# Scores from stacked high and low parts in 32-row tiles, in a four-layer transformer-like residual chain

## Chip, core and metric

One NeuronCore of a Trainium2 chip runs the whole program. The metric is the device time in microseconds of one execution. The kernel before takes 665.44 us, the median of three runs (665.05 to 665.44).

## What is computed

32 sequences of 128 tokens with 128 channels pass four residual layers, `x = x + layer(x)`. Layer 0 is a LoRA with one of four languages per sequence. Layer 1 is attention with 16 heads of width 8, in which each token of a second input attends to the keys of `x` and to itself:

```python
q = (query @ Wq + bq).reshape(b, l2, H, DH).transpose(0, 2, 1, 3)
k = (key @ Wk + bk).reshape(b, l1 + l2, H, DH).transpose(0, 2, 1, 3)
score_prev = jnp.einsum('bhqd,bhkd->bhqk', q, k[:, :, :l1]) * SCALE
score_self = (q * k[:, :, l1:]).sum(-1, keepdims=True) * SCALE
score_prev = jnp.where(mask[:, None, None, :], score_prev, -jnp.inf)
weights = jax.nn.softmax(jnp.concatenate([score_prev, score_self], -1), axis=-1)
```

Layers 2 and 3 are mixtures of dense blocks (`relu(x @ wi) @ wo` with 512 hidden channels): experts picked by the sequence's label, shared blocks for all, and a gate that is a softmax of a small network of the first token's outputs.

## The kernel before

Four sequences are a group, eight groups are the loop. Everything stands transposed: 128 channels on the partitions, 4 x 128 tokens along the free dimension. The work of layers 2 and 3 of one group is cut into 32 units (`f1` is the product with wi and `f2` that with wo; units 0 to 3 and 12 to 19 belong to experts, the others to shared blocks). The attention of the next group is written by hand into the gaps between those units. The lists `START`, `SECOND`, `STEADY` and `LAST` (lines 118 to 171) are this order: a step at 9.5 stands after unit 9's f1 and unit 8's f2. `a` is the group under way, `p` the next one, `f` and `l` the ones before. Every engine walks through the same list and issues only its own part of each step; semaphores tie the engines together. A wait therefore holds up all that stands behind it on its engine.

fp32 products that are shared by all sequences are made of three fp32r passes: a tile is split into a high part (a copy rounded to fp32r, on ACT) and a low part (the rest, on DVE or POOL), and `hi_passes` and `lo_pass` (lines 651 to 658) add hi x hi, lo x hi and hi x lo. Other products are plain fp32, for which the trace shows two matmul records each.

The steps of attention that matter here, with their lines:
- `proj` (696, 1043, 1314): keys, k_self and q from x1 and s2, evacuated by ACT with their bias; DVE fills padded keys, then makes `k_heads`: four copies of keys, each multiplied by a mask that leaves one head of each 32-row block (L1331). `q_heads` (L1339) is the same for q.
- `S` (732): scores with queries on the partitions, for the maximum. For each of four row blocks g one fp32 matmul of 32 rows x 512 columns, `q[rows, b]` against `k_heads[rows, :, b, :]`: the mask lets one matmul serve four heads (L741). `M` (1342) takes the maximum on DVE, in two halves.
- `mexp`, `mt`, `m_heads`: the maxima are spread, turned and multiplied into four masked tiles.
- `E` (814): the scores turned, `keys[rows, b]` against `q_heads[rows, :, b, :]` (L826), with the negative maximum added by a second matmul (L833); `X` (1070) is the exponential, `AV` (836) the product with v in four column tiles (L850).

`START` holds the first group, with paths of its own (`half`, `first_e`, `pair_t`, `first_wo`) and the setup: the constants are loaded on ACT's queue, of which `const[:, 0:512]` and the labels share the semaphore `tables_in`; DVE's `natural` waits for it to make `perm`, needed by `biases`. The shared weights arrive in parts of the ring and of `outs` and are split once (`high_w`, `split_w`). The ring has six tiles of 512 KB for the experts' weights, which SP refills when a unit has freed one (`refill`, line 546).

Of the kernel before, what the change touches and what calls it, by code (L numbers as in the profile page):

```python
# [112 lines left out]
def heads(step, name):  # L113
# [4 lines left out]
START = [a("load"), a("consts"), a("load_s"), *[a("warm", k) for k in range(7)], a("lora1"), *[a("warm", k) for k in range(3)],  # L118
         a("stage"), a("natural"), a("lora2"), a("split_s"), a("masks"), a("low_w", 0), a("split_x"), a("ones"), a("biases"),
         a("low_w", 1), a("pad"), a("proj"), a("first_k"), a("late_masks"), a("proj_v", 0), a("proj_v", 1), p("load"),  # L120
         a("half", 0), a("half", 1), a("self"), *heads(a, "first_q"), a("half", 2), a("half", 3), a("M", 0), a("half", 4), a("M", 1), a("half", 5), *[a("warm_v", k) for k in range(6)], a("high_w", 0), a("high_w", 1),
         a("M", 2), a("M", 3), a("pair_exp", 0), a("pair_t", 0), a("half", 7), a("M", 4), a("pair_max", 0), a("half", 6),
         a("M", 5), *[a("pair_heads", jj) for jj in range(J)], a("E_first", 0), a("M", 7), a("M", 6),
         a("pair_exp", 1), a("X", 0), a("weights"), a("split_w", 0), a("split_w", 1), a("E_first", 1), a("pair_t", 1),
         a("pair_max", 1), a("self_sub"), a("X", 1), a("AV", 0), *[a("pair_heads", J + jj) for jj in range(J)],
# [7 lines left out]
    {0: [f("split2")], 1.5: [a("lora2"), a("split_s")], 2: [a("split_x")], 2.5: [a("proj"), p("load")],  # L133
     3.5: [f("high_w", 2)], 4: [a("self")], 4.5: [f("split_w", 2)], 5: [a("S", 0), a("M", 0)], 5.5: [a("M", 1)], 6.5: [a("q_heads", 0), a("q_heads", 1)],
     7: [f("high_w", 3)], 7.5: [f("split_w", 3)], 8: [a("S", 1), a("M", 2)], 8.5: [a("M", 3)], 9.5: [a("q_heads", 2), a("q_heads", 3)],
     11: [f("hid", 0), a("proj_v", 0), f("logit", 0), a("S", 2), f("soft", 0), a("proj_v", 1), f("mix2"), a("M", 4)],
     12.5: [a("M", 5)], 12.75: [f("high_w", 4)], 14: [a("S", 3), f("split3"), a("M", 6), f("split_w", 4)], 14.5: [a("M", 7)],
     15: [a("mexp")], 15.5: [a("mt")], 16: [*heads(a, "m_heads"), a("self_sub")],
     16.75: [a("self_w")], 17: [a("E", 0), a("X", 0)], 17.5: [a("X", 1)],
# [4 lines left out]
     27.5: [p("lora2"), p("split_s")], 28: [p("split_x")], 28.5: [p("proj"), p("proj_v", 0), p("proj_v", 1)],  # L144
     29.5: [p("q_heads", 0)], 30: [p("self"), p("q_heads", 1)], 30.5: [p("q_heads", 2)], 31: [p("q_heads", 3)],
     31.5: [p("S", 0), p("M", 0)]}), started=2)

STEADY = among_units(join(
    {0: [f("split2"), a("M", 1)], 0.5: [a("S", 1), a("M", 2)], 1: [a("M", 3)], 1.5: [l("hid", 1), a("S", 2), a("M", 4)],
     2: [l("logit", 1), a("M", 5), l("soft", 1)],  # L150
     3.5: [a("S", 3), a("M", 6), l("mix3", 0)], 4.5: [a("M", 7), l("mix3", 1)], 5.5: [a("mexp"), l("mix3", 2)],
# [22 lines left out]
def cond_resid_kernel(nc, xT, sT, lens, labels, langs, loraA, loraBe, wqkvo, vecs, shared, experts2,  # L174
# [8 lines left out]
    with ExitStack() as ctx:  # L183
# [77 lines left out]
        v_self = sb("v_self", [P, NB, P])  # L261
        s_self = s2
        v_sb = sb("v_sb", [P, NB, P])
        k_heads = sb("k_heads", [P, J, NB, P])
        q_heads = sb("q_heads", [P, J, NB, P])
        m_heads = sb("m_heads", [P, J, NB, P], F32R)
        vpad = sb("vpad", [P, NB, G, J, J * DH])
# [220 lines left out]
        def run(handlers, engine):  # L488
# [4 lines left out]
            for t in range(2, groups):  # L493
                walk(handlers, STEADY, t)
# [1088 lines left out]
```

## Time and profile before

| | before |
|---|---|
| median of 3 runs | 665.44 us |
| profiled execution | 664.25 us |
| its span, first to last instruction | 662.4 us |
| TensorE matmul busy | 632.2 us (95%) |
| DVE, ACT, POOL busy | 398.2, 335.9, 137.6 us |
| mean granted TensorE clock | 0.99 |
| HBM read, written | 58.26, 2.10 MB |

Busy times are sums over the instructions of one engine. Register, branch, semaphore and DMA-issuing instructions are not counted as busy. Matmuls are pipelined, so records of matmuls that follow each other overlap: what a step occupies is read from its start to the start of the next. PE is TensorE, PEld its weight loads. An fp32 matmul shows as two records. SPq and ACTq are the DMA issues of SyncE and of ACT.

### The profile page before, as it was taken

The numbers are of one execution on the slowest core, as the hardware profiler recorded it, in microseconds if no ns is written. First come the engines' busy times: TensorE is split into PE (matmuls) and PEld (weight loads), VectorE is DVE, ScalarE is ACT, GpSimd is POOL, SyncE is SP. The second block draws the span as 40 slices with busy tenths as digits, with TensorE's granted clock in tenths as the row PEclk, the third lists the DMA queues.
The fourth block names the chain that finished last, engine by engine and source line by source line (L and its number), as shares of the span: only waits on it lengthen the run. The fifth ranks groups of instructions, "written<-read, shape, count | busy, mean of one in ns | idle before, by whom it ended". The sixth has DMA issues, their size and how long they took to land.

```text
span 662.4 us, 12454 instructions
## 1 busy us (share of the span) xinstructions
PE 632.2 (95%) x4652; PEld 474.6 (72%) x4652; DVE 398.2 (60%) x834; ACT 335.9 (51%) x540; POOL 137.6 (21%) x199
## 2 busy tenths in 40 slices
PE   7779989999999999999999999999999999999996
PEld 5346576576787768777687767877687775979785
DVE  5887744874567637665466745676376664542425
ACT  3735465437535374544736375353745447354442
POOL 2211020037002330026002070023400260006000
PEclk8979999999999999999999999999999999999999
DMA  7045043013170313404062141703135040614200
GB/s 273 12 165 152 25 132 123 18 33 127 43 230 0 100 60 125 148 0 137 23 211 62 33 127 44 228 1 100 61 116 157 1 129 15 199 57 135 71 3 17
DMA packets 20147, 61.16 MB, mean 92 GB/s; under 512 B 3380, under 2 KB 3832, under 8 KB 20088
## 3 DMA queue, kind: packets, MB, share of 16 engines
q1 hardware_dynamic: 19224, 60.05, 28.4%
q8 instruction: 38, 0.62, 0.4%
q10 hardware_dynamic: 864, 0.32, 0.2%
q14 instruction: 21, 0.17, 0.1%
HBM read 58.26 MB, written 2.10 MB: 91 GB/s over the span
## 4 chain that ended last, share of the span: by engine, by line
PE 80%; DVE 10%; ACT 7%; issue 3%; DMA 1%; ACTq 0%; POOL 0%; DVEq 0%
PE banks L900 14%; PE banks L933 13%; PE banks L653 13%; PE banks L658 12%; PE banks L654 11%; PE banks L741 4%; PE banks L826 2%; PE banks L850 2%; PE banks L955 2%; ACT m_heads L1081 2%; DVE m_nat L1348 1%; DVE x L1459 1%; ACT h_hi L1135 1%; ACT probs L1076 1%; PE banks L730 1%
## 5 line engine op out<-in xcount | busy, mean ns | idle before, releaser
L1413 DVE SCALAR_TENSOR_TENSOR h_lo<-banks,h_hi 128x512 fp32r<-128x512 f32 x160 | 110.4, 690 | 132.1 <-ACT h_hi L1135 131.9
L1135 ACT ACTIVATE h_hi<-banks 128x512 fp32r<-128x512 f32 x160 | 95.7, 598 | 107.7 <-PE banks L658 103.7
L900 PEld LDWEIGHTS banks<-x,ring 128*128 128x128 f32 x768 | 94.6, 194 | 27.7 <-issue 11.6
L900 PE MATMUL banks<-x,ring 128*128 128x128 f32 x768 | 104.9, 282 | 7.1 <-DVE x L1459 5.5
L933 PE MATMUL banks<-h_ex,ring 128*128 128x128 f32 x768 | 103.6, 278 | 0.0
L933 PEld LDWEIGHTS banks<-h_ex,ring 128*128 128x128 f32 x768 | 94.5, 192 | 6.2 <-ACT h_ex L1132 2.1
L1348 DVE TENSOR_REDUCE m_nat<-banks 128x8 f32<-128x1024 f32 x64 | 76.6, 1218 | 27.1 <-PE banks L741 25.6
L1132 ACT ACTIVATE h_ex<-banks,wab_g 128x512 f32<-128x512 f32 x64 | 44.1, 689 | 76.2 <-PE banks L900 76.1
L1076 ACT ACTIVATE probs<-banks 128x1024 f32<-128x1024 f32 x64 | 63.7, 1027 | 26.5 <-PE banks L833 25.3
L653 PE MATMUL banks<-x_hi,sh_hi 128*128 128x512 f32 (+1 forms) x168 | 74.1, 441 | 0.0
L653 PE MATMUL banks<-h_hi,sh_hi 128*128 128x512 f32 x160 | 70.0, 438 | 0.4
L658 PE MATMUL banks<-h_lo,sh_hi 128*128 128x512 f32 x160 | 65.4, 409 | 2.0 <-DVE h_lo L1413 1.8
L658 PE MATMUL banks<-x_lo,sh_hi 128*128 128x512 f32 (+1 forms) x168 | 65.0, 387 | 0.0
L654 PE MATMUL banks<-x_hi,sh_lo 128*128 128x512 f32 (+1 forms) x168 | 64.8, 386 | 0.0
L654 PE MATMUL banks<-h_hi,sh_lo 128*128 128x512 f32 x160 | 62.7, 392 | 0.0
L653 PEld LDWEIGHTS banks<-h_hi,sh_hi 128*128 128x128 f32 x160 | 30.0, 187 | 27.4 <-ACT h_hi L1135 11.0
L628 POOL TENSOR_TENSOR kf<-s,k_self 128x256 f32<-128x256 f32 x16 | 11.7, 729 | 163.0 <-DVE k_self L1396 163.0
L1135 ACT ACTIVATE h_ex<-banks 128x512 f32<-128x512 f32 x32 | 19.1, 597 | 50.9 <-PE banks L900 50.9
L1149 ACT ACTIVATE outs<-banks 128x512 f32<-128x512 f32 x54 | 32.2, 597 | 22.6 <-PE banks L658 16.9
L590 POOL TENSOR_TENSOR vpad<-v_sb,mask_g 128x128 f32<-128x128 f32 x32 | 16.1, 504 | 131.4 <-ACT v_sb L1061 131.4
L653 PEld LDWEIGHTS banks<-x_hi,sh_hi 128*128 128x128 f32 x168 | 31.7, 189 | 16.3 <-issue 8.9
L658 PEld LDWEIGHTS banks<-h_lo,sh_hi 128*128 128x128 f32 x160 | 30.0, 188 | 17.2 <-DVE h_lo L1413 11.4
(185 smaller groups left out, 915.3 us busy)
## 6 DMA issues: line engine op xcount, KB each, us to landing
ring<-experts SPq DMA_DIRECT2D x96, 512.0 KB, 4.0
x<-xT SPq DMA_DIRECT2D x8, 256.0 KB, 2.8
s<-sT SPq DMA_DIRECT2D x8, 256.0 KB, 3.9
out<-x SPq DMA_DIRECT2D x7, 256.0 KB, 2.0
ring<-shared SPq DMA_DIRECT2D x3, 512.0 KB, 6.3
outs<-shared SPq DMA_DIRECT2D x2, 512.0 KB, 8.2
wraw<-wqkvo SPq DMA_DIRECT2D x1, 256.0 KB, 5.0
const<-consts ACTq DMA_DIRECT2D x1, 256.0 KB, 4.4
```

The source lines that it names most:

```text
L653: nc.tensor.matmul(out_ap, a_hi, b_hi, start=start, stop=False)
L654: nc.tensor.matmul(out_ap, a_lo, b_hi, start=False, stop=False)
L658: return nc.tensor.matmul(out_ap, a_hi, b_lo, start=False, stop=stop)
L741: last = nc.tensor.matmul(scores(i, b)[:, g], q[rows, b], k_heads[rows, :, b, :], start=True, stop=True)
L900: last = nc.tensor.matmul(bank[:, cc * P:cc * P + P], ring[:, n % RING, cc * P:cc * P + P], src, start=True, stop=True)
L933: last = nc.tensor.matmul(bank[:, c * P:c * P + P], ring[:, n % RING, F + cc * P:F + cc * P + P], h_ex[:, u % 2, cc], start=(cc == 0 and o ...
L1076: nc.scalar.activation(probs[:, b % 3, two].rearrange("p g j t -> p g (j t)"), exp_banks(i, k), ACT.Exp).then_inc(act_exp, 1)
L1132: nc.scalar.activation(dst, bank_h[u % 2], ACT.Relu, scale=wab_g[:, o - SUMMED, c:c + 1]).then_inc(act_unit, 1)
L1135: nc.scalar.activation(dst, bank_h[u % 2], ACT.Relu).then_inc(act_unit, 1)
L1149: nc.scalar.activation(outs[:, TILE[o]].rearrange("p b t -> p (b t)"), out_bank(j, o), ACT.Copy).then_inc(act_out, 1)
L1348: nc.vector.tensor_reduce(m_nat[:, b, heads], scores(i, b)[:, 2 * half:2 * half + 2].rearrange("p g (j t) -> p (g j) t", j=J), AXX, ALU.ma ...
L1413: nc.vector.scalar_tensor_tensor(h_lo[:, u % 2], bank_h[u % 2], 0.0, h_hi[:, u % 2].bitcast(F32), ALU.max, ALU.subtract).then_inc(dve_lo, 1)
```

## The change

- For all groups but the first, keys and q are split into a high part (ACT, into x1_hi and s2_hi) and a low part (DVE, into x1_lo and s2_lo). SP writes the four tiles to DRAM (`save`) and reads them back (`stack`) as `k_stack` and `q_stack`, in which a 32-row block holds, for one head, k's rows as high, low, high, low and q's as high, high, low, low.
- `S` and the first half of `E` are then sixteen fp32r matmuls of 32 rows x 128 columns, one for each head, in place of four fp32 matmuls. `k_heads` and `q_heads` are made for the first group only, and lie in the ring tiles 1 to 4.
- The steps move: the projections stand at 23.5 instead of 24.5, in the second group S(0) at 8 instead of 5, and the third group's S(0) moves from 31.5 to 0.5 of the next round (`FIRST_SCORES`).
- The first group: const has its own semaphore, `perm` is a step of its own, q is evacuated ahead of k_self, there are more filler matmuls (`warm`), ring tiles 1 to 4 are fetched later, and the second shared weight is staged in `outs`.
- The gate: the weights of experts are made with five DVE operations instead of ten; the copy `wab_g` moves from `mix2` to `hid`.

```diff
+    {0: [f("split2")], 1.5: [a("lora2"), a("split_s")], 2: [a("split_x")], 2.5: [a("proj"), a("proj_v", 0), p("load")],
+     3: [a("k_high"), a("q_high"), a("k_low"), a("q_low")], 4: [a("self"), a("save")], 4.5: [f("high_w", 2)], 5: [f("split_w", 2)],
+     5.5: [a("stack"), f("high_w", 3)], 6: [f("split_w", 3)], 8: [a("S", 0), a("M", 0)], 8.5: [a("M", 1)],
...
-     21.5: [p("lora2")], 22: [p("split_s")], 22.5: [p("split_x")], 24.5: [p("proj"), p("proj_v", 0), p("proj_v", 1)],
-     27: [p("self")], 28: [p("q_heads", 0)], 28.5: [p("q_heads", 1)], 29: [p("q_heads", 2)], 29.5: [p("q_heads", 3)],
-     30: [p("S", 0), p("M", 0)]}))
+     20.5: [p("lora2")], 21: [p("split_s")], 21.5: [p("split_x")], 23.5: [p("proj"), p("proj_v", 0), p("proj_v", 1)],
+     24.5: [p("k_high"), p("q_high")], 25: [p("k_low"), p("q_low"), p("save")], 26: [p("self"), p("stack")],
+     30: [p("S", 0), p("M", 0)]}
...
-        TABLES = [(const[:, 0:4 * P], consts[:, 0:4 * P]), (ints[:, 1], labels)]
+        TABLES = [(ints[:, 1], labels)]
...
+        SAVES, K_STACKS, Q_STACKS = 2 * G * 16, G * 16, 2 * G * 16
+        def blocks(parts):
+            cells = parts.rearrange("j s d g b t -> (j s d g b t)")[0:2 * P * NB * P]
+            return cells.rearrange("(g r d j n) -> g r d j n", g=G, r=2, d=DH, j=J)
...
+            def save_part(tile, parts, part, s):
+                for g in range(G):
+                    rows = slice(J * DH * g, J * DH * (g + 1))
+                    sp.dma_start(blocks(parts)[g, part].rearrange("d j n -> j d n"),
+                                 tile[rows].rearrange("p b t -> p (b t)").bitcast(F32)).then_inc(s, 16)
+            def save(i, _):
+                wait(sp, k_stacked, K_STACKS * (i - 1))
+                wait(sp, act_k_hi, i)
+                save_part(x1_hi, k_parts, 0, k_saved)
+                wait(sp, dve_k_lo, i)
+                save_part(x1_lo, k_parts, 1, k_saved)
+                wait(sp, q_stacked, Q_STACKS * (i - 1))
+                wait(sp, act_q_hi, i)
+                save_part(s2_hi, q_parts, 0, q_saved)
+                wait(sp, dve_q_lo, i)
+                save_part(s2_lo, q_parts, 1, q_saved)
+            def stack(i, _):
+                wait(sp, pe_st, 4 * i + 1)
+                wait(sp, k_saved, SAVES * i)
+                for g in range(G):
+                    rows = slice(J * DH * g, J * DH * (g + 1))
+                    both = blocks(k_parts)[g].rearrange("r d j n -> (r d) (j n)").unsqueeze(0)
+                    sp.dma_start(k_stack[rows].rearrange("p j b t -> p (j b t)").bitcast(F32),
+                                 both.broadcast_to([2, 2 * DH, J * NB * P])).then_inc(k_stacked, 16)
+                wait(sp, q_saved, SAVES * i)
+                for g in range(G):
+                    for part in range(2):
+                        row = J * DH * g + 2 * DH * part
+                        one = blocks(q_parts)[g, part].rearrange("d j n -> d (j n)").unsqueeze(0)
+                        sp.dma_start(q_stack[row:row + 2 * DH].rearrange("p j b t -> p (j b t)").bitcast(F32),
+                                     one.broadcast_to([2, DH, J * NB * P])).then_inc(q_stacked, 16)
...
             def S(i, b):
                 if b == 0:
-                    wait(pe, dve_k_heads, i + 1)
+                    wait(pe, k_stacked, K_STACKS * i)
+                    wait(pe, q_stacked, Q_STACKS * i)
...
-                for g in range(G):
-                    rows = slice(J * DH * g, J * DH * (g + 1))
-                    last = nc.tensor.matmul(scores(i, b)[:, g], q[rows, b], k_heads[rows, :, b, :], start=True, stop=True)
+                for jj in range(J):
+                    for g in range(G):
+                        rows = slice(J * DH * g, J * DH * (g + 1))
+                        last = nc.tensor.matmul(bank_a[g][:, jj * P:jj * P + P], q_stack[rows, jj, b], k_stack[rows, jj, b],
+                                                start=(jj == 0), stop=(jj == J - 1), skip_group_check=True)
...
-                for jj in range(J if i else J // 2):
-                    last = nc.vector.tensor_scalar(flat(k_heads[:, jj]), flat(keys), head_mask[:, jj:jj + 1], None, ALU.mult)
-                last.then_inc(dve_k_heads, 1)
+                for jj in range(0 if i else J // 2):
...
+            def k_low(i, _):
+                wait(dve, act_k_hi, i)
+                wait(dve, pe_proj, 5 * i + 1)
+                low(x1_lo[:], keys[:], x1_hi[:]).then_inc(dve_k_lo, 1)
```

## Rows read from the trace of the kernel before

**Rows 1.** The page: TensorE's busy time; the chain that ended last, by engine.
```profile
PE 632.2 (95%) x4652; PEld 474.6 (72%) x4652; DVE 398.2 (60%) x834; ACT 335.9 (51%) x540; POOL 137.6 (21%) x199
...
PE 80%; DVE 10%; ACT 7%; issue 3%; DMA 1%; ACTq 0%; POOL 0%; DVEq 0%
```

**Rows 2.** Groups by line and shape: busy us, mean ns of one, idle before.
```profile
L741 PE MATMUL banks<-k_heads,q 32*128 32x512 f32 x224 | 31.9, 640 | 1.0 <-DVE m_nat L1348 1.0
L826 PE MATMUL banks<-q_heads,keys 32*128 32x512 f32 x224 | 31.9, 640 | 0.0
...
L1339 DVE TENSOR_SCALAR q_heads<-q,head_mask 128x512 f32<-128x512 f32 x28 | 12.7, 491 | 0.0
L1331 DVE TENSOR_SCALAR k_heads<-keys,head_mask 128x512 f32<-128x512 f32 x30 | 12.6, 482 | 0.3
L1181 DVE TENSOR_TENSOR x_lo<-x,x_hi 128x512 fp32r<-128x512 f32 x16 | 11.0, 685 | 4.0 <-ACT x_hi L1000 4.0
```

**Rows 3.** Order of time, steady group: start us, us, engine, line, operation, count.
```profile
251.37 2.05 PE L900 MATMUL banks<-x,ring 128*128 128x128 f32 x16 [0.77 <-DVE x L1459]
...
255.35 1.08 PE L850 MATMUL banks<-probs,vpad 128*32 128x128 f32 x32
256.36 1.16 PE L933 MATMUL banks<-h_ex,ring 128*128 128x128 f32 x8
...
299.33 1.14 PE L741 MATMUL banks<-k_heads,q 32*128 32x512 f32 x8
300.40 1.16 PE L900 MATMUL banks<-x,ring 128*128 128x128 f32 x8
...
314.18 1.14 PE L826 MATMUL banks<-q_heads,keys 32*128 32x512 f32 x8
314.74 0.81 PE L833 MATMUL banks<-m_heads,ones 32*128 32x512 f32 x4
...
315.60 0.50 PE L653 MATMUL banks<-h_hi,sh_hi 128*128 128x512 f32 x1
```

**Rows 4.** The same view, from the projections to the first score step.
```profile
277.81 0.40 PE L653 MATMUL banks<-x_hi,w_hi 128*128 128x512 f32 x1
...
279.79 0.91 DVE L1325 COPY_PREDICATED keys<-pad_key,k_first 128x128 f32<-128x128 uint8 x4
...
281.25 0.39 PE L725 MATMUL banks<-wraw,x 128*128 128x128 f32 x2
...
288.06 0.60 ACT L1149 ACTIVATE outs<-banks 128x512 f32<-128x512 f32 x1
...
290.01 1.14 PE L741 MATMUL banks<-k_heads,q 32*128 32x512 f32 x8
```

**Rows 5.** DMA issues: count, KB each, median us from issue to landing.
```profile
lora_be<-loraBe SPq DMA_DIRECT2D x1, 34.0 KB
lora_a<-loraA SPq DMA_DIRECT2D x1, 32.0 KB, 2.8
```

**Rows 6.** Busy us by stretch; the last three columns: PEclk, DMA share, GB/s.
```profile
256.00:257.00 1.00, 1.00 (x21) 0.80 (x14) 1.00 (x2) 0.15 (x1) 0.00 (x0) 1.00 0.90 356
...
41.60:48.40 6.80, 4.71 (x18) 3.99 (x19) 4.85 (x11) 0.60 (x1) 1.45 (x2) 0.50 0.02 6
```

**Rows 7.** Order of time, SyncE's queue: start us, us of the issue.
```profile
313.35 0.35 SPq L561 DMA_DIRECT2D out<-x  x1
313.74 0.43 SPq L540 DMA_DIRECT2D x<-xT  x1
```

**Rows 8.** The chain that ended last, in order of time, first group: start us, us.
```profile
3.10 5.83 DMA ints<-labels
...
36.47 0.24 DVE wab L1268
...
44.91 3.72 PE banks L900 x16
```

More of the change, by code:

```diff
@@ L115, in heads @@
     return [step(name, jj) for jj in range(J)]
[L118 to L125, printed above, removed]
+START = [a("load"), a("consts"), a("load_s"), *[a("warm", k) for k in range(7)], a("lora1"), *[a("warm", k) for k in range(7)],
+         a("stage"), a("natural"), a("lora2"), a("warm"), a("perm"), a("split_s"), a("masks"), a("low_w", 0), a("split_x"), a("ones"),
+         a("biases"), a("low_w", 1), a("pad"), a("proj"), a("first_k"), a("late_masks"), a("proj_v", 0), a("proj_v", 1), p("load"),
+         a("half", 0), a("half", 1), a("self"), *heads(a, "first_q"), a("half", 2), a("half", 3), a("M", 0), a("half", 4),
+         a("M", 1), a("half", 5), *[a("warm_v", k) for k in range(6)],
+         a("M", 2), a("M", 3), a("pair_exp", 0), a("pair_t", 0), a("high_w", 0), a("half", 7), a("M", 4), a("pair_max", 0),
+         a("half", 6), a("M", 5), *[a("pair_heads", jj) for jj in range(J)], a("high_w", 1), a("E_first", 0), a("M", 7), a("M", 6),
+         a("X", 0), a("pair_exp", 1), a("weights"), a("split_w", 0), a("E_first", 1), a("pair_t", 1),
+         a("pair_max", 1), a("self_sub"), a("X", 1), a("AV", 0), *[a("pair_heads", J + jj) for jj in range(J)], a("split_w", 1),
          a("weights_sum"), a("X", 2), a("X", 3), a("E_first", 2), a("self_w"), a("AV", 1), a("X", 4),
@@ L819, in E_keys @@
                 if b == 0:
-                    wait(pe, dve_q_heads, J * i)
                     wait(pe, dve_max, 8 * (i + 1))
@@ L823, in E_keys @@
                     wait(pe, act_exp, 8 * i + 2 * b)
-                for g in range(G):
-                    rows = slice(J * DH * g, J * DH * (g + 1))
-                    nc.tensor.matmul(bank_a[g], keys[rows, b], q_heads[rows, :, b, :], start=True, stop=False)
+                for jj in range(J):
+                    for g in range(G):
+                        rows = slice(J * DH * g, J * DH * (g + 1))
+                        nc.tensor.matmul(bank_a[g][:, jj * P:jj * P + P], k_stack[rows, jj, b], q_stack[rows, jj, b],
+                                         start=(jj == 0), stop=False, skip_group_check=True)
             def E_max(i, b):
@@ L832, in E_max @@
                     rows = slice(J * DH * g, J * DH * (g + 1))
-                    last = nc.tensor.matmul(bank_a[g], ones[rows], m_heads[rows, :, b, :], start=False, stop=True)
+                    last = nc.tensor.matmul(bank_a[g], ones[rows], m_heads[rows, :, b, :], start=False, stop=True,
+                                            skip_group_check=True)
                 last.then_inc(pe_st, 1)
@@ L1090, in pair_heads, with k_high, q_high @@
                                      scale=max_mask[:, jj:jj + 1]).then_inc(act_m_heads, 1)
+            def k_high(i, _):
+                wait(act, dve_keys, i + 1)
+                wait(act, pe_proj, 5 * i + 1)
+                high(x1_hi[:], keys[:]).then_inc(act_k_hi, 1)
+            def q_high(i, _):
+                wait(act, act_proj, 5 * i + 3)
+                wait(act, pe_proj, 5 * i + 4)
+                high(s2_hi[:], q[:]).then_inc(act_q_hi, 1)
             def first_q(i, jj):
-                nc.scalar.activation(flat(q_heads[:, jj]), flat(q), ACT.Copy,
+                nc.scalar.activation(q_heads[:, jj].rearrange("p b t -> p (b t)"), flat(q), ACT.Copy,
                                      scale=head_mask[:, jj:jj + 1]).then_inc(act_first_q, 1)
@@ L1417, in hid @@
             def hid(j, layer):
+                if layer == 0 and not ahead(j):
+                    nc.vector.tensor_copy(wab_g[:], wab[:, :, bass.ds(j * NB, NB)]).then_inc(dve_wab, 1)
                 wait(dve, pe_hid, 2 * j + layer + 1)
```

119 lines of the change are left out of this document (75 added, 44 removed).

## The prediction

> **What bounds the kernel now.** I read the page first: TensorE is busy for 632.2 of 662.4 us, and the chain that ended last runs 80% through it [rows 1]. DVE (60%), ACT (51%) and POOL (21%) have slack. So in the steady groups a microsecond less on TensorE is a microsecond less in the end, and a microsecond in which TensorE stands still is one more. Then the groups of instructions by line, for how many matmul records the scores make and what one lasts [rows 2]; the order of time in a steady group, for what a step occupies from its start to the next one's start [rows 3] and for the road from the projections to the first score step [rows 4]; the DMA issues and their landings [rows 5], the busy share of the DMA engines in a stretch [rows 6], and what SyncE needs to issue one transfer [rows 7]. The last rows are for the first group [rows 8]. The profiled execution took 664.25 us, 1.2 under the median of 665.44; the sum is made on it and 1.2 are added at the end.
>
> **Part 1, the scores on TensorE (gain).** A score step S of one sequence is four fp32 matmuls of 32 rows and 512 columns, two records each: it starts at 299.33 and the next matmul at 300.40, so 1.07 us. An E step takes 314.18 to 315.60, 1.42 us, of which the first half is the same work [rows 3]. 224 records at each of L741 and L826 are 28 + 28 steps (seven groups of four; the first group has lines of its own and keeps them) [rows 2]. The change makes each of these 56 halves into sixteen fp32r matmuls of 128 columns, one pass instead of four, each with its own weights. No row shows fp32r at 32 rows and 128 columns. From below: the four fp32r matmuls of L833, which stream as many columns per row tile, add 1.42 - 1.07 = 0.35 us. From above: 1.07, no gain at all. The nearest row is L850: 32 records of 128 columns in four tiles, started at 255.35 with the next matmul at 256.36, so 0.032 us a pair and 0.50 for sixteen [rows 3]. I take 0.50: the gain is 56 x 0.57 = 32 us (ends 0 and 40).
> A rule speaks against this. In the profile sixteen full-array matmul records with their own loads pass in 2.05 us, 0.128 each [rows 3], so the loads lie almost wholly under the matmuls although all use the same rows. The Trainium skill (TensorE: Matmul & The Clock Gate, "LDWEIGHTS (loading the stationary operand)" and "Part 3: Packing small matmuls — row/col tiling") has a load cost its 128 columns over 1.2, about 107 ns, and overlap only with matmuls of other row groups. By that rule an estimate for the four loads and four matmuls of one row tile is 0.64 us and the gain 24 us; the trace does not agree with it, and the sum goes by the row.
>
> **Part 2, DVE and ACT (no gain).** Removed on DVE: 28 masked copies of keys (482 ns) and 28 of q (491 ns) [rows 2], 27 us in all; added: 14 subtractions at 685 ns, 9.6 us. ACT gets 14 more copies of 512 columns. Both engines have slack, and what hides them is TensorE's own work; the masked copies were not what S waited for (keys are ready at 280.7, S starts at 290.01 [rows 4]). Taken at 0. What they cost if that cover goes: k_high and q_high stand in ACT's order behind the evacuation of unit 23, and that delays the saves below.
>
> **Part 3, the round trip through DRAM (cost).** Each group now issues on SP sixteen saves (64 KB each) and twelve loads (four of 256 KB for k, eight of 128 KB for q), 1 MB out and 2 MB in, and S(0) waits for all of it. Behind that wait stands everything in TensorE's order. On SP the saves and their waits stand ahead of the store and of the next group's refills; those come at unit 2, after S(0), and cost nothing more.
> *The time that covers it.* Before, the first projection matmul starts at 277.81 and S(0) at 290.01: 12.2 us [rows 4]. The projections move one unit earlier (24.5 to 23.5), S(0) stays at unit 30; one shared unit is six passes, some 1.4 us. TensorE would reach S(0) 13.6, say 14 us after the projections start.
> *The time at which the saves can begin.* ACT's copy of unit 23's output stands ahead of k_high: the projections hold TensorE for 3.8 us (277.81 to 281.64 [rows 4]) and f1(24) and f2(23), six passes, for 1.4 more, so unit 23's sum is ready at 5.2 us, and copy and k_high take 0.6 each (288.06 shows such a copy [rows 4]): k_high is done at about 6.5 us, q_low at 8.
> *Over how many DMA engines.* This is what decides, and the bounds are far apart. The stretch from 256 to 257 us, with loads of 128 rows, moved 356 GB/s at a share of 0.90: 356 / (16 x 0.90) = 24.7 GB/s per engine [rows 6]. If all sixteen carry these transfers, 3 MB take 8 us and SP's issuing is the slower part: 28 issues at 0.35 to 0.43 us, 0.40 on average [rows 7], are 11.2 us. If each transfer is split only over its outermost count, the saves (outermost count 4 in DRAM, j) go over four engines, and the loads (outermost count 2, the repetition) over two. The nearest row is the only transfer in which the outermost count is not 128: lora_be, 68 rows. Alone of all issues it has no landing time, where lora_a beside it with 32 KB has one [rows 5]; the profile gives one only when sixteen engines report. So a count that sixteen does not divide is not spread over sixteen engines; 68 allows four. I take two engines for the loads and four for the saves, always the same ones (were they others each time, the case would be near rival B).
> The Trainium skill (DMA: Bandwidth & Descriptors, "Why a DMA increments its semaphore by 16 and not by 1") states it outright: the largest k up to 16 that divides both sides' slowest dimension, and on this path the lowest-numbered k engines. By that rule the estimate is the same; the trace agrees as far as the missing landing goes, and no row shows a count of two.
> *The sum.* Saves: 1.05 MB / (4 x 24.7 GB/s) = 10.6 us, from 7.5 (first bytes about 1 us after k_high) to 18.1. K: 1.05 MB / (2 x 24.7) = 21.2 us, to 39.3. Q: 21.2 us on the same two engines, to 60.5, landed at 61. TensorE is there at 14: it stands for 47 us. With all SP work and saves hidden and 8 KB pieces a little faster, 40 us; with loads of experts in the way, 52. Seven groups: 7 x 47 = 329 us (280 to 364). The second group (projections at 2.5, S(0) at 8) and the third (28.5, and 0.5 of the next) have about as much cover, within 3 us.
>
> **Part 4, TensorE's clock.** After the standstill in the first group the granted clock is 0.50, the lower of its two levels (1.2 instead of 2.4 GHz), for 6.8 us [rows 6], and sixteen expert matmul records take 3.72 us [rows 8] instead of 2.05 [rows 3]. Seven resumptions at about 2 us: 14 us (0 to 24).
>
> **Part 5, first group and gate (gain).** The transposition constant no longer waits for the labels, which end a wait of 5.83 us [rows 8] of which perm and, behind it on DVE, x1 need only the first part (0.3 to 0.5 us); q's evacuation comes ahead of k_self's; the ten small DVE operations of wab become five (0.24 us for one [rows 8]); more fillers hold the clock. The half-clock stretch could give back at most half of its 6.8 us. I take 4 us (0 to 8). The later fetches of ring tiles 1 to 4 are covered, since their first use is after the first group's attention.
>
> **The sum.** 664.25 - 32 - 4 + 329 + 14 = 971; with 1.2 for the median 972 us.
>
> **Rivals.**
> - A (forecast), transfers on two and four engines: 972 us, own range 900 to 1015.
> - B, sixteen engines carry them and SP's issuing sets the time: 6.5 + 11.2 + about 2.4 for the last landing = 20.1 against 14, so 6 us a group. 665.4 - 36 + 7 x 6 + up to 14 for the clock: 671 to 685, say 676 (655 to 700 with the ends of part 1). For it: large transfers all land in 2 to 4 us in this trace. Against it: lora_be.
> - C, on the other side: the whole round trip lies under TensorE's work and S(0) does not wait. It decides when saves, loads and issues take under 14 - 6.5 = 7.5 us after k_high. Then 665.4 - 36 = 629 us. Against it: 28 issues alone are 11.2 us [rows 7]; it needs issues of small transfers below 0.2 us each.
> - D, the score matmuls are not shorter (the change does not do what it says): the cost of a small piece, its weight load or its passes eat the gain. 32 us more: 1004 with A's transfers.
>
> **How the numbers follow.** A 0.55, B 0.25, C 0.15, D 0.05. The time is A's. The range, 655 to 1015 us, takes in A, B and D's middle and leaves C and the tails, together 0.2, out; it is wide because the two bounds of one count are. About 0.2% is what a measurement can tell from no change. Faster: C and a small part of B, 0.19; within 0.2%: 0.03; slower: 0.78.
>
> **What would show it.** A: in the steady windows TensorE stands some 40 us ahead of S(0), its wait ended by the DMA of q_stack; the DMA share in that stretch is about 0.12 (two of sixteen); the saves and loads have no landing time; the DMA queue's share rises by far more than its bytes over 16 engines would make. B: the idle time before S(0) is 4 to 8 us and SP issues without a break through it. C: no idle time there, a period per group near 74 us. Part 1: S from its start to the next start at 0.35 to 0.65 us; D at 1.0. Part 4: a PEclk of 0.5 after each standstill. The prediction falls if S(0)'s wait is short, if the transfers land in a few us, or if the refills of the ring begin to make TensorE wait elsewhere.

## The result, and the profile after

The changed kernel takes 986.08 us (median; 985.84 to 986.57) where the kernel before, on the same chip, takes 665.44: a ratio of 1.482 (95% interval 1.479 to 1.485). The profiled execution has a span of 984.6 us. In the page of the changed kernel, these lines answer to those of [rows 1]; the second is the granted clock in 40 slices, the third the DMA queue that SyncE feeds (packets, MB, share of 16 engines).

```profile
PE 633.5 (64%) x5110; PEld 507.7 (52%) x5110; DVE 385.0 (39%) x787; ACT 342.0 (35%) x554; POOL 136.9 (14%) x199
...
PEclk9895589855899569995699956998569985699999
...
q1 hardware_dynamic: 25216, 82.07, 23.7%
...
PE 50%; issue 17%; DMA 15%; SPq 8%; DVE 5%; ACT 4%; POOL 0%; DVEq 0%; ACTq 0%; POOLq 0%
```

TensorE is busy for as long as before (633.5 against 632.2 us), now only 64% of the span: its idle time is 351.1 us (984.6 - 633.5), where it was 30.2, 321 more. The chain that ended last ran 80% through TensorE [rows 1]; now 40% of it is issue, DMA and SyncE's queue. Seven times the clock falls to half for a long stretch. Where the idle time lies is told by the groups of instructions (out <- in, form, count; busy us and mean ns; idle time ahead, with what ended it) and by the DMA issues (count, KB each, us to landing where there is one):

```profile
L811 PE MATMUL banks<-k_stack,q_stack 32*128 32x128 f32 x448 | 23.5, 337 | 326.8 <-issue 326.8
```
```profile
k_stack<-k_parts SPq DMA_DIRECT2D x28, 256.0 KB
q_stack<-q_parts SPq DMA_DIRECT2D x56, 128.0 KB
...
k_parts<-x_hi SPq DMA_DIRECT2D x28, 64.0 KB
```

326.8 us stand ahead of S(0), in seven pieces of 45.6 to 50.0 us, 46.7 on average. "Issue" means that the profile links no releaser to the wait; and no load or save has a landing time, as lora_be had none [rows 5]. One group in order of time, SyncE's queue first (start, us, us of all its issues, count), then TensorE, then the busy time in the stretch between (the last three numbers are the granted clock, the DMA share and GB/s):

```profile
427.25 2.66 SPq L557 DMA_DIRECT2D k_parts<-x_hi  x4
429.96 2.47 SPq L557 DMA_DIRECT2D k_parts<-x_lo  x4
432.53 2.48 SPq L557 DMA_DIRECT2D q_parts<-s_hi  x4
435.06 2.46 SPq L557 DMA_DIRECT2D q_parts<-s_lo  x4
437.62 2.53 SPq L578 DMA_DIRECT2D k_stack<-k_parts  x4
440.19 15.99 SPq L585 DMA_DIRECT2D q_stack<-q_parts  x8
```
```profile
480.36 1.12 PE L811 MATMUL banks<-k_stack,q_stack 32*128 32x128 f32 x16 [45.64 <-issue]
```
```profile
442.00:486.00 44.00, 5.64 (x27) 4.55 (x28) 2.21 (x3) 0.60 (x1) 0.00 (x0) 0.50 0.11 45
```

The last issue is over at 456.18, S(0) starts at 480.36: transfers, not issues, keep it waiting. Of 16 engines a share of 0.11 is busy, which is two, and they bring 45 GB/s. The steps themselves did get shorter. S and the first E of the group, at full clock, each with what starts next:

```profile
491.23 0.67 PE L811 MATMUL banks<-k_stack,q_stack 32*128 32x128 f32 x16
491.83 1.16 PE L973 MATMUL banks<-x,ring 128*128 128x128 f32 x8
...
505.13 0.67 PE L897 MATMUL banks<-q_stack,k_stack 32*128 32x128 f32 x16
505.63 0.46 PE L905 MATMUL banks<-m_heads,ones 32*128 32x512 f32 x4
506.55 0.50 PE L721 MATMUL banks<-h_hi,sh_hi 128*128 128x512 f32 x1 [0.46 <-ACT outs L1241]
```
```profile
43.63 3.52 PE L973 MATMUL banks<-x,ring 128*128 128x128 f32 x16 [0.79 <-DVE x L1502]
```

S takes 0.60 us instead of 1.07 [rows 3]. This E is busy for 0.96 us (to 505.63 + 0.46), but the next matmul starts 1.42 behind its start, as before [rows 3]: TensorE now waits for ACT there. The other E steps do gain: all 28 E steps, each from its start to the start of what follows it, take 29.9 us where they took 41.7. With 28 x 0.47 = 13.2 for S at full clock the scores gain 25.0 us. In the first group the first sixteen expert matmuls start at 43.63 instead of 44.91 [rows 8]: 1.3 us, less than what runs of one kernel differ by (663.87 to 665.99 for the kernel before).

The clock takes back as much. TensorE's busy time within the stretches at half clock is 64.3 us, where it was 8.1; two of these stretches (from and to, us, TensorE's busy time and matmul records, granted clock, DMA share, GB/s):

```profile
128.70:135.50 6.80, 6.80 (x43) 0.50 0.00 0
190.10:251.50 61.40, 16.00 (x107) 0.50 0.15 59
```

56 us more of work at half clock are worth at most half, 28 us. The sum on the profiled executions: 662.4 + 326.8 - 25.0 - 1.3 + 28 = 990.9 for a span of 984.6. The 6 us too many are not taken apart to the end; TensorE's idle time outside of the standstills is 24.3 us instead of 30.2, which is part of them.

### The profile page after: what moved, and what is told of

It reads as the page before. It is cut to its first block, busy times and chain, and to the rows that moved or that the text cites. A ratio compares the mean times of both kernels' runs of the same rounds, so it can differ in the third digit from the quotient of the medians.

```text
span 984.6 us, 13572 instructions
## 1 busy us (share of the span) xinstructions
PE 633.5 (64%) x5110; PEld 507.7 (52%) x5110; DVE 385.0 (39%) x787; ACT 342.0 (35%) x554; POOL 136.9 (14%) x199
## 3 DMA queue, kind: packets, MB, share of 16 engines
q1 hardware_dynamic: 25216, 82.07, 23.7%
## 4 chain that ended last, share of the span: by engine, by line
PE 50%; issue 17%; DMA 15%; SPq 8%; DVE 5%; ACT 4%; POOL 0%; DVEq 0%; ACTq 0%; POOLq 0%
DMA k_stack<-k_parts 15%; PE banks L973 10%; PE banks L1006 9%; PE banks L721 7%; PE banks L726 7%; SPq L557 7%; PE banks L722 6%; PE banks L811 2%; PE banks L923 2%; PE banks L1028 1%; SPq L578 1%; DVE m_nat L1449 1%; ACT m_heads L1163 1%; DVE x L1561 1%; ACT h_hi L1227 1%
## 5 line engine op out<-in xcount | busy, mean ns | idle before, releaser
L811 PE MATMUL banks<-k_stack,q_stack 32*128 32x128 f32 x448 | 23.5, 337 | 326.8 <-issue 326.8
L811 PEld LDWEIGHTS banks<-k_stack,q_stack 32*128 32x128 f32 x448 | 19.3, 235 | 332.1 <-issue 330.4
L973 PE MATMUL banks<-x,ring 128*128 128x128 f32 x768 | 109.5, 291 | 2.8 <-DVE x L1561 1.2
L1006 PE MATMUL banks<-h_ex,ring 128*128 128x128 f32 x768 | 106.2, 282 | 0.0
L973 PEld LDWEIGHTS banks<-x,ring 128*128 128x128 f32 x768 | 99.2, 202 | 13.3 <-issue 6.0
L1006 PEld LDWEIGHTS banks<-h_ex,ring 128*128 128x128 f32 x768 | 97.1, 196 | 5.3 <-ACT h_ex L1224 1.4
L721 PE MATMUL banks<-h_hi,sh_hi 128*128 128x512 f32 x160 | 73.8, 461 | 2.9 <-ACT outs L1241 2.8
L726 PE MATMUL banks<-h_lo,sh_hi 128*128 128x512 f32 x160 | 68.7, 429 | 2.2 <-DVE h_lo L1514 2.1
L722 PE MATMUL banks<-h_hi,sh_lo 128*128 128x512 f32 x160 | 65.8, 411 | 0.0
L700 POOL TENSOR_TENSOR x_lo<-x,x_hi 128x512 fp32r<-128x512 f32 x8 | 10.6, 1319 | 332.8 <-ACT x_hi L1073 332.8
```

The costliest lines, as they stand in the source:

```text
L721: nc.tensor.matmul(out_ap, a_hi, b_hi, start=start, stop=False)
L722: nc.tensor.matmul(out_ap, a_lo, b_hi, start=False, stop=False)
L726: return nc.tensor.matmul(out_ap, a_hi, b_lo, start=False, stop=stop)
L811: last = nc.tensor.matmul(bank_a[g][:, jj * P:jj * P + P], q_stack[rows, jj, b], k_stack[rows, jj, b], start=(jj == 0), stop=(jj == J - 1) ...
L973: last = nc.tensor.matmul(bank[:, cc * P:cc * P + P], ring[:, n % RING, cc * P:cc * P + P], src, start=True, stop=True)
L1006: last = nc.tensor.matmul(bank[:, c * P:c * P + P], ring[:, n % RING, F + cc * P:F + cc * P + P], h_ex[:, u % 2, cc], start=(cc == 0 and o ...
```

## The experiments

The theory, A: S(0) waits because each load runs on two DMA engines, which follows from the outermost count of its source. The rivals: B, the issues on SyncE and the landings set the time whatever the engines; and that something else of the change costs the 320 us. All are the changed kernel but for the edit shown, save e5_start. The kernel before took 665.0 to 665.6 us beside each of them.

### The trip taken out of all groups but the second (e3_notrip)

```diff
             def save(i, _):
+                if i > 1:
+                    return
...
-                    wait(pe, k_stacked, K_STACKS * i)
-                    wait(pe, q_stacked, Q_STACKS * i)
+                    wait(pe, k_stacked, K_STACKS)
+                    wait(pe, q_stacked, Q_STACKS)
```
(`stack` likewise. The later groups so use the second group's stacks, and the output is not the reference's.) Expected:

> The changed kernel with saves and loads in the second group alone; the later groups take their scores from the second group's k_stack and q_stack, so this part of the computation is left out and the output is not the reference's. It leaves the splits, the new order and the fp32r scores. Theory A (only the trip through DRAM costs): one standstill of 47 to 50 us stays, the other six go: 986 - 6 x 46.7 - 6 x 2 for the clock = 694 us (685 to 705); less the last standstill that would be 645, under the kernel before. Rival (the new scores or the moved steps cost of themselves, and the standstill covers it): 986 - 6 x 46.7 plus what comes to light, over 715 us.

Measured: 699.3 us (ratio 1.052, 1.050 to 1.054), within the 685 to 705 of A. The six trips cost (986.1 - 699.3) / 6 = 47.8 us each, so with none at all the kernel would take about 651.5: the trips cost 335 us and the rest of the change gains 14. The second group's standstill, the one that is left, is longer than the six others, 50.9 us against 46.1 on average ((326.8 - 50.0) / 6), so the gain is rather 19. Rivals of the "something else" kind fall. The gain is still less than the 26.3 of the rows (25.0 + 1.3): some 6 us of the difference are a new loss of 1.4 us a group, told at the end; the rest is not taken apart.

### The loads cut so that more engines run (e1_loads)

```diff
-                    sp.dma_start(k_stack[rows].rearrange("p j b t -> p (j b t)").bitcast(F32),
-                                 both.broadcast_to([2, 2 * DH, J * NB * P])).then_inc(k_stacked, 16)
+                    for e in range(2):
+                        row = J * DH * g + 2 * DH * e
+                        sp.dma_start(k_stack[row:row + 2 * DH].rearrange("p j b t -> p (j b t)").bitcast(F32),
+                                     both).then_inc(k_stacked, 16)
```
(q in the same way, 16 loads of 8 rows.)

> The changed kernel with the same bytes, but no repetition inside a load: k_stack in eight loads of 16 rows (source count 16) and q_stack in sixteen loads of 8 rows (source count 8), instead of four and eight loads with an outermost count of two. Theory A (a transfer runs on as many engines as its outermost count allows; two engines are what holds S(0) up): k takes 1.05 MB / (16 x 24.7) = 2.7 us and q 1.05 / (8 x 24.7) = 5.3 us instead of 21 each, SP's issuing then sets the end: saves end 10 us after they begin, 24 issues of 0.4 are 9.6, landing 2.4, so the standstill ahead of S(0) falls from 46.7 to about 15 us and the time to 986 - 7 x 32 = 762 us (740 to 800). Theory B (SP's issuing sets the time, not the number of engines): twelve issues more in each group, 7 x 12 x 0.4 = 34 us more, 1020 us.

Measured: 837.0 us (six runs took 826.3 to 843.5, the profiled one 826.3). The number of issues rises from 28 to 40 and the time falls by 149 us: B, which wanted 1020, falls. But A's own number, 762 (740 to 800), is missed by 75: S(0) waits for 24.6 us (172.5 / 7), not 15. The stretch of the k loads, and that of the q loads:

```profile
360.00:368.00 8.00, 0.00 (x0) 0.00 (x0) 0.00 (x0) 0.00 (x0) 0.00 (x0) 0.54 0.99 146
370.00:378.00 8.00, 0.00 (x0) 0.00 (x0) 0.00 (x0) 0.00 (x0) 0.00 (x0) 0.50 0.52 83
```

The engines are there, as A says: 16 of them for sources of 16 rows (share 0.99), eight for sources of 8 rows (0.52). They are slower: 146 / 16 = 9 GB/s each, where two engines had brought 45 / (16 x 0.11) = 26 each. Something else caps the rate once the engines are many. The expectation of 762 rested on 24.7 GB/s per engine, and that is what failed.

### Only the order of three dimensions (e9_order)

```diff
-                    both = blocks(k_parts)[g].rearrange("r d j n -> (r d) (j n)").unsqueeze(0)
+                    both = blocks(k_parts)[g].rearrange("r d j n -> (r d) (j n)").unsqueeze(1)
-                                 both.broadcast_to([2, 2 * DH, J * NB * P])).then_inc(k_stacked, 16)
+                                 both.broadcast_to([2 * DH, 2, J * NB * P])).then_inc(k_stacked, 16)
...
-                        one = blocks(q_parts)[g, part].rearrange("d j n -> d (j n)").unsqueeze(0)
+                        one = blocks(q_parts)[g].rearrange("r d j n -> d r (j n)")
```

> The changed kernel with the 32 rows of a head group in the order part, row of the head, copy, instead of copy, part, row: the same 28 DMAs a group, the same bytes, the same saves. Only the first dimension of a load's source differs: a k load has 16 rows with the two copies inside (it had 2 copies outside, and ran on 2 engines), a q load 8 rows with the two parts inside (it had 2 outside). Theory A (a DMA runs on as many engines as its source's first dimension allows): k loads on 16 engines into 32 SBUF rows, as in the run with the doubled DRAM rows (217 to 272 GB/s: 1 MB in 4 to 5 us), q loads on 8 engines into 16 rows (82 to 131 GB/s: 8 to 12 us), so S(0) starts 10 to 16 us after the other work is done: 651.5 + 7 x 13 + 8 for the clock = 750 us (725 to 775). Theory B (the 28 issues and the landings hold it up, not the engines): the time of the changed kernel, 975 to 990 us.

Measured: 794.7 us (ratio 1.196, 1.190 to 1.202). The same 28 transfers, the same bytes, the same saves, and 191 us less: this is the cleanest case against B, and for A's cause. A's number was 750, its range 725 to 775; S(0) waits for 19.6 us (137.5 / 7) where 13 were expected. k loads, then q loads of one group:

```profile
353.00:358.00 5.00, 0.00 (x0) 0.00 (x0) 0.00 (x0) 0.00 (x0) 0.00 (x0) 0.67 0.91 225
...
362.00:367.00 5.00, 0.00 (x0) 0.00 (x0) 0.00 (x0) 0.00 (x0) 0.00 (x0) 0.50 0.47 121
```

Sixteen engines into 32 rows bring 225 GB/s, eight engines into 16 rows 121. In e1_loads sixteen engines into 16 rows brought 146 and eight into 8 rows 83: twice the engines for the same 16 rows gave little (121 to 146), twice the rows more.

### Every second row (e12_step)

```diff
-                        row = J * DH * g + 2 * DH * part
-                        one = blocks(q_parts)[g].rearrange("r d j n -> d r (j n)")
-                        sp.dma_start(q_stack[row:row + 2 * DH].rearrange("p j b t -> p (j b t)").bitcast(F32),
+                        one = blocks(q_parts)[g, part].rearrange("d j n -> d (j n)").unsqueeze(1)
+                        at = J * DH * g + part
+                        sp.dma_start(q_stack[at:J * DH * (g + 1):2].rearrange("p j b t -> p (j b t)").bitcast(F32),
```
(k's parts lie in DRAM in the order row, part, so that its rows match.)

> The run with the row order part, row, copy moved 1 MB of k into 32 rows a transfer at 225 GB/s and 1 MB of q into 16 neighbouring rows a transfer at 121 to 129 GB/s, the latter at a DMA share of 0.5 (eight engines). Open is whether a q load is slow because it has eight engines, or because its 16 rows lie side by side. Here the row order is row, part, copy, and each q load fills every second row of the 32: the same eight engines, the same 16 rows a transfer, the same 28 DMAs and bytes, k as before. If the engines or the number of rows set the rate: q stays at 121 to 129 GB/s and the time at 795 us (788 to 802). If it is where the rows lie, since neighbouring rows share a way into the memory: twice as many ways, so up to 8 x 26.5 = 212 GB/s, some 180; q's last 8.5 us shrink to 5 to 6, the standstill from 19.6 to 16 or 17 us, the time to 770 (760 to 780). The Trainium skill (SBUF — State Buffer, Door 1: The DMA port swizzle) has groups of four neighbouring partitions share one of 16 ports; by it the second case holds.

Measured: 775.2 us (ratio 1.166, 1.163 to 1.169), 19.5 us less than e9_order; S(0) waits for 16.4 us (114.6 / 7). The q loads:

```profile
349.00:353.00 4.00, 0.00 (x0) 0.00 (x0) 0.00 (x0) 0.00 (x0) 0.00 (x0) 0.50 0.50 207
```

The same eight engines (share 0.50), the same 16 rows a transfer, 207 GB/s instead of 121, which is 26 per engine again. So the cap is neither the engines nor the number of rows but which rows they are: 16 side by side are slow, 16 spread over 32 are not. One thing more differs, the source: here a q load reads each row of DRAM twice, in e9_order it reads twice as many rows once. That reading twice makes a load faster is unlikely: into 32 rows, loads that read each row twice (e9_order, 225) and once (e6_dup below, 219) go equally fast. The rule of the Trainium skill (SBUF — State Buffer, "Door 1: The DMA port swizzle") that four neighbouring partitions share one of the 16 ports fits this: 16 neighbours reach four ports, every second row of 32 reaches eight. Its figure for a port (DMA: Bandwidth & Descriptors, "Where 436 GB/s comes from": 32 bytes at 850 MHz, 27 GB/s) gives as an estimate 218 GB/s for eight ports, which the 225 and 207 above agree with within some 5%. For four ports it gives as an estimate 109, and there the measured 121 to 146 are higher; loads of other rows that follow may overlap there, which no run took apart.

### The copies made by the saves (e6_dup), S(0) later (e8_duplater), both ideas together (e11_best)

```diff
+                for copy in range(2):
+                    block = 2 * copy + part if s is k_saved else 2 * part + copy
+                    sp.dma_start(blocks(parts)[block].rearrange("d c n -> c d n"),
+                                 tile[:].rearrange("p b t -> p (b t)").bitcast(F32)).then_inc(s, 16)
```
(The DRAM tensors are enlarged to 32 rows of 16 x 512.)

> The changed kernel with the doubling moved into the saves: the DRAM tensors hold 32 rows per head group (each part twice), a save writes all 128 partitions at once (8 saves a group instead of 16), a load fills 32 partitions of a stack from 32 distinct rows (8 loads instead of 12, none with a broadcast), so no DMA's first dimension is below 16. The 28 issues become 16. Theory A (the standstill is the few engines of each DMA): issues 16 x 0.62 = 10 us from 427.25, two landings, then 1 MB of q by the last loads: S(0) can start some 5 to 10 us after the other work is done, where it was 46.7; 699.3 - 47.8 = 651.5 without any trip, plus 7 x 7: 700 us (685 to 720). If what caps the rate is how few SBUF rows a load fills (131 GB/s into 16 rows in the run with split loads), 32 rows let through 262 GB/s, which gives the same 700; if the cap is one for all loads, 2 MB at 131 GB/s take 16 us, the standstill is 15 and the time 755. Theory B (the round trip as such, whatever its shape, holds S(0) up for over 40 us): 940 to 986 us.

Measured: 750.1 us (ratio 1.126, 1.121 to 1.132); outside of 685 to 720, and far from B's 940. It is near the 755 that the expectation had for loads at 131 GB/s, but their rate is another, as the last line below shows. All saves and loads have landing times now (in e9_order, the k loads on sixteen engines have them and the q loads on eight do not), and S(0) waits for 12.8 us (89.6 / 7) instead of 7:

```profile
L809 PE MATMUL banks<-k_stack,q_stack 32*128 32x128 f32 x448 | 23.2, 334 | 89.6 <-issue 89.6
```
```profile
k_stack<-k_parts SPq DMA_DIRECT2D x28, 256.0 KB, 5.5
q_stack<-q_parts SPq DMA_DIRECT2D x28, 256.0 KB, 7.1
```
```profile
339.00:342.00 3.00, 0.00 (x0) 0.00 (x0) 0.00 (x0) 0.00 (x0) 0.00 (x0) 0.50 1.02 219
```

All sixteen engines are taken, at the 219 GB/s that 32 neighbouring rows let through, and saves and loads together move 4 MB a group. Then S(0) was moved behind the split of x2 in every group:

```diff
-                walk(handlers, among_units(join(SCORES if t > 2 else FIRST_SCORES, STEADY)), t)
+                walk(handlers, among_units(join(FIRST_SCORES, STEADY)), t)
```

> The run with the doubled DRAM rows, and S(0) of every group from the third on moved behind the split of x2 of the next step of the schedule (the order that the third group already has), with nothing ahead of it left waiting for the stacks. Theory A: the cover grows by what TensorE does from the old place of S(0) to the new one, some 5 to 8 us, which takes most of the 7 us left: 655 to 685 us, 668 as the middle; the price is that the eight maxima steps are packed closer, 0 to 2 us a group. Theory B: within 10 us of the run with the doubled rows alone, over 930 us.

Measured: 741.9 us (ratio 1.114, 1.110 to 1.118), far above the 655 to 685. The wait shrinks by 3.0 us a group (68.3 / 7 = 9.8 left), 21 in all, but the time only by 8. The other 13 are in TensorE's busy time, 647.2 us against 633.1: 86.2 us of it are at half clock, where e6_dup has 64.9. Why the clock is lower for longer was not tried. Last, a variant with 16 issues as well but only 3 MB, the high parts split earlier and S(0) later (its edit is not shown):

> Everything that shortened the standstill so far, together, without the doubled saves: DRAM tensors of 16 rows, each save writes a whole tile (4 a group), k loads with the copies inside (4, 16 engines, 32 SBUF rows), q loads of 16 distinct rows (8, 16 engines), the high parts split right behind the projections, and S(0) of every group behind the split of x2. 16 issues of 0.62 us, 3 MB a group where the run with doubled rows moved 4. From the saves' first issue to S(0) that run took 20.6 us; with 3 MB and 131 to 240 GB/s for the loads it should take 17 to 18, starting 2 to 3 us earlier, with 3 us more of other work ahead of S(0): a standstill of some 4 us (2 to 8) a group. Theory A: 651.5 + 28 + 6 for the clock and the denser maxima = 686 us (668 to 715). Whether any form of the round trip beats the kernel before (665.4) is what it is to show; by this it does not. Theory B: above 725 us.

Measured: 736.4 us (ratio 1.105, 1.100 to 1.110), over A's 668 to 715 and, by the number, in the range of that expectation's B (above 725). S(0) waits for 9.3 us a group (64.8 / 7), not 4, and 82.7 us of TensorE's work are at half clock. The q loads, of 16 neighbouring rows, are again the slow part: at 328.67 the first is issued, at 340.93 S(0) starts. No form of the round trip that was run beats the kernel before.

### The clock kept up by filler matmuls (e4_fill)

```diff
+                    for _ in range(FILL):
+                        nc.tensor.matmul(bank_a[0][:], sh_hi[:, 0, 0:P], sh_hi[:, 0, 0:512], start=True, stop=True)
                     wait(pe, k_stacked, K_STACKS * i)
                     wait(pe, q_stacked, Q_STACKS * i)
```

> The changed kernel with 195 filler matmuls (fp32r, 512 columns, 0.228 us each, 44.5 us) on TensorE ahead of its wait for k_stack and q_stack in each group, so that TensorE does not stand still. Theory A, part 4 (each standstill is followed by some microseconds at the lower clock): the granted clock stays at 1.0 after S(0), and 14 us come back (7 x 2): 972 us (962 to 978). Rival (the work after S(0) waits for DVE, not for TensorE's clock): 986 us within 3.

Measured: 978.0 us (ratio 1.470, 1.466 to 1.473), the upper end of the range. With work in the standstill the mean clock is 0.977 instead of 0.813, and 8 us come back. TensorE still works for 39.7 us at half clock, 16 of them from the end of the third group's standstill on. The wait itself is not shortened. With so little idle time left, the profile now names what ends it (us, times, longest):

```profile
PE banks L814 <- DMA q_stack<-q_parts: 17.9, 7, 5.9
```

### The small pieces of S cut again (e7_halves)

```diff
                 for jj in range(J):
-                    for g in range(G):
...
+                    for c in range(0, P, P // 2):
+                        for g in range(G):
```
(Each half has 64 columns of k_stack and loads its weights again.)

> The changed kernel with each of the sixteen score matmuls of S cut into two of 64 moving columns (same stationary rows, loaded again): 32 matmuls a step, the same columns in all. The step took 0.60 us from its start to the next instruction's, where the forecast had 0.50. If the step is bounded by its columns: still 0.60, 28 steps, no change, 986 us (984 to 988). If it is bounded by the weight loads, or by a price for each matmul: 1.1 to 1.2 us a step, 28 x 0.55 = 15 us more on TensorE where it is the bound, 1001 us (995 to 1005).

Measured: 1006.6 us (ratio 1.510, 1.502 to 1.517), just over the 995 to 1005 of the second case.

```profile
488.31 1.92 PE L812 MATMUL banks<-k_stack,q_stack 32*128 32x64 f32 x32 [45.98 <-issue]
490.16 0.79 PE L721 MATMUL banks<-h_hi,sh_hi 128*128 128x512 f32 x1
...
495.83 1.08 PE L812 MATMUL banks<-k_stack,q_stack 32*128 32x64 f32 x32
496.84 1.16 PE L975 MATMUL banks<-x,ring 128*128 128x128 f32 x8
```

At full clock 32 pieces take 1.01 us, 0.032 each, where 16 of twice the columns take 0.60, 0.0375 each: half the columns save 15% of a piece. So a piece costs for being a load and a matmul, hardly for its columns. At half clock the step goes from 1.05 to 1.85 us. All 28 S steps together, ten of them at half clock in the changed kernel, go from 21.5 to 36.1 us, 14.6 of the 20 us more.

### The first group's edits alone (e5_start)

The kernel before with a semaphore of its own for const, `perm` as a step, seven fillers instead of three and the five gate operations (q's earlier evacuation and the later fetches of the ring tiles are not in it):

```diff
-        TABLES = [(const[:, 0:4 * P], consts[:, 0:4 * P]), (ints[:, 1], labels)]
+        TABLES = [(ints[:, 1], labels)]
...
+            def perm_(i, _):
+
+                dve.wait_ge(const_in, 16)
```

> The kernel before with the change's edits of constants and gate alone: const on its own semaphore and ahead of vec, perm a step of its own behind lora2, seven and one filler matmuls in place of three, wab in five DVE operations. The order of q and k_self, the later fetches and the scores stay as before. Part 5 of the prediction: 4 us less, 661 us (657 to 665). Rival (the first group's end is set by the chain through fin and the reciprocals, and its start by the loads): no change, 665.

Measured: 665.05 us (ratio 0.9998, 0.9987 to 1.0008). No gain, against the 4 us expected.

## Why the prediction was right, and where its steps missed

The forecast was rival A, 972 us; 986 were measured, inside its own range of 900 to 1015. By its steps:

**Part 3, the round trip: held, but for the issues.** The standstill was put at 47 us and 329 in all; 46.7 and 326.8 were measured. Its times held too: from the projections' start (420.81 in the group shown) k_high is done after 6.4 us (6.5 forecast), TensorE has nothing left to do after 13.9 (14), and S(0) starts after 59.6 (61). The saves ran at a DMA share of 0.26, which is four engines. The step that decided, two engines for loads, is shown three ways: the share of 0.11, the 191 us that the mere order of dimensions gave (e9_order), and the landing times that came back in e6_dup. The argument from lora_be's missing landing was sound. One sign that was forecast did not come: the share of SyncE's DMA queue was to rise by far more than its bytes, and it fell, from

```profile
q1 hardware_dynamic: 19224, 60.05, 28.4%
```

to 23.7%. In engine time that is 24% more (23.7% of 984.6 us against 28.4% of 662.4) for 37% more bytes. Two engines carried 26 GB/s each (above) and sixteen 24.7 [rows 6]: a byte took no more engine time on two, fourteen engines just stood idle. SyncE's issues were sized wrong: 0.62 us each for saves (2.46 / 4), not the 0.40 of [rows 7]. It cost nothing here, since two engines were the slower part, but it would have moved rival B: e6_dup is the nearest to B that was built, sixteen engines for every transfer (16 issues and 4 MB a group instead of 28 and 3), and S(0) waits for 12.8 us a group, where B said 6. B's arithmetic had the transfers hidden behind the issues, and they were not: 32 neighbouring rows took 219 GB/s, not the 356 of [rows 6].

**Part 1, the scores: the mechanism held, the size was off.** The term was 0.50 us a step, from L850's row; 0.60 was measured for S. E gains less, 0.42 us a step on average, since the first E of each group now waits for ACT. The gain was 25.0 us, not 32. L850's 0.032 a piece is reached here only with 64 columns (e7_halves). The estimate by the Trainium skill (TensorE: Matmul & The Clock Gate, "LDWEIGHTS (loading the stationary operand)" and "Part 3: Packing small matmuls — row/col tiling") that the prediction weighed and set aside, 0.64 us and a gain of 24, came closer to the measured 0.60 and 25. Choosing L850 over it moved the total by 7 us. D, no gain, is out.

**Part 2: held.** DVE is busy for 385.0 us instead of 398.2 [rows 1], ACT for 342.0 instead of 335.9, and where they end waits of TensorE, little changed: 2.8 us of new waiting for ACT behind the first E steps, and 4.3 us less for DVE ahead of the first expert matmuls (1.2 instead of 5.5).

**Part 4, the clock: the mechanism held, the size was half.** The step that missed is "seven resumptions at about 2 us", 14 us with a range to 24. The trace has 56 us more of work at half clock than before, worth up to 28. A resumption has 4 to 7 us of such work, worth 2 to 3.5, the third group's has 16, and the second group falls to half clock once more for 6.8 us (the lines above). e4_fill bears the size out in part: with 24.6 us less of work at half clock (39.7 against 64.3) TensorE's busy time without the fillers falls by 10.6 us, and 8 come back in the kernel's time. At that rate the 56 us are worth 24.

**Part 5: missed.** 4 us were forecast, 1.3 came, and e5_start shows that the separate constant, the fillers and the shorter gate gave none of them. What is left for the 1.3 are the earlier q evacuation and the moved steps, not tried alone, or the spread of the runs. The step that failed is "the half-clock stretch could give back": in the changed kernel it still lasts through the sixteen matmuls of 3.52 us (3.72 before [rows 8]).

**C fell**: there was no group in which S(0) did not wait. The sum of the parts, 971 for the profiled execution, is 14 us low, little beside 327. The misses pull the same way: part 1 forecast 7 us too much gain, part 5 nearly 3, and the clock cost 10 to 14 more, less 2 for the standstills. What makes up for the rest, some 4 to 8 us, stays open.

## What to carry to other kernels

Before a tile goes through DRAM, count for each transfer the outermost dimension of both sides and the rows that it fills: a broadcast or a repetition belongs inside, not outside, and a transfer should reach rows far apart. A missing landing time in the list of DMA issues is the sign of a transfer on fewer than sixteen engines, and can be read in the trace before the change is made. And set what the shape of a trip costs against what it saves: here some 25 us of matmul time were to be had, and even the shortest trip that was run left 65 us of waiting. Count the work behind each wait too: 56 us more of TensorE's work than before ran at half clock, which cost about as much as the new scores gained.

## What the runs showed of the hardware that was not expected

**Neighbouring rows.** Loads in pieces of 8 KB bring 207 GB/s into every second row of 32 and 121 into 16 rows side by side, both on eight engines; above.

**The clock can fall with TensorE busy.** In e3_notrip, without standstills, the period of a group is 73.9 us twice and then 75.3. In the later ones the granted clock is at half for 3.4 us although TensorE has no idle time in it and 0.09 us in the three us ahead of it; what ran ahead were the gate's small matmuls, a 32-row score step and two short steps:

```profile
440.28:443.69 3.41, 3.41 (x66) 3.10 (x66) 2.52 (x12) 2.01 (x3) 0.00 (x0) 0.51 0.02 5
```
```profile
438.18 0.67 PE L901 MATMUL banks<-q_stack,k_stack 32*128 32x128 f32 x16
438.93 0.83 PE L1032 MATMUL banks<-outs,g_sb 128*128 128x4 f32 x6
439.69 0.50 PE L909 MATMUL banks<-m_heads,ones 32*128 32x512 f32 x4
440.13 0.40 PE L1065 MATMUL banks<-weighed,const 128*128 128x12 f32 x2
440.45 3.56 PE L927 MATMUL banks<-probs,vpad 128*32 128x128 f32 x64
```

The 64 AV matmuls of L927 take 3.56 us there. That the shorter score steps brought it on was not tried; it takes 1.4 us a group from their gain (75.3 - 73.9).
